# Attention scores: two-part float32r products on 64 contraction rows, the two passes on separate row halves, and weighing in column halves

## The diff under test

q and k are kept as two float32r parts (rounded, and the rest) in place of three bfloat16 parts. Three stacked products (hi*hi, hi*lo, lo*hi) take 48 contraction rows, 50 with the two rows of the maximum, so a group fits into half of the 128 rows: even groups lie on rows 0 to 63, odd ones on rows 64 to 127 of the same tensors. The two passes that run beside each other belong to neighbouring groups, so they use different halves, and TensorE's program takes their products in turn by columns issued. Each group is now worked in two halves of 512 queries; a bank holds several heads where the causal width is narrow, and one reduction or exponential takes them together. A causal mask is now two products of 64 rows in place of one of 128. The exponentials' pass has three PSUM buffers in place of two. In a key tile with several pieces, the weighing of the tile before is issued in two column halves, one in the middle of the tile and one at its end. The loops over groups are written out. In the projections the third part and its steps on ScalarE, VectorE and GpSimd are gone. The feed-forward stage has its intermediate buffers arranged otherwise.

```diff
-Q_PARTS = [0, 0, 1, 1, 0, 2]
-K_PARTS = [0, 1, 0, 1, 2, 0]
-SROWS = HD * len(Q_PARTS)
+HALF = P // 2
+Q_HALVES = [0, 0, 1]
+K_HALVES = [0, 1, 0]
+SROWS = HD * len(Q_HALVES)
 AROWS = SROWS + 2
...
+def load_qk(p, sp, layer, g, q, k):
+    s = g % SLOTS
+    base, rows = s % 2 * HALF, slice(g * GD, (g + 1) * GD)
+    for j in range(len(Q_HALVES)):
+        to = slice(base + j * HD, base + (j + 1) * HD)
+        for c in range(HALVES):
+            sp.dma_start(q[to, c, :, :].bitcast(F32), p.q_scr[layer][Q_HALVES[j], rows, c * CH:(c + 1) * CH].rearrange("(h d) t -> d h t", d=HD)).then_inc(p.qk_in[layer][s], 16)
+        sp.dma_start(k[to, :, :].bitcast(F32), p.k_scr[layer][K_HALVES[j], rows, :].rearrange("(h d) t -> d h t", d=HD)).then_inc(p.qk_in[layer][s], 16)
...
-                def last_part(b, h, u):
-                    k = u % 2
-                    pool.wait_ge(part_done[1], unit(b, h, u) + 1)
-                    nc.gpsimd.tensor_tensor(parts[u][:, 2, :], rest[k][:], parts[u][:, 1, :], ALU.subtract).then_inc(part_done[2], 1)
...
-                def second_part(b, h, u):
-                    k = u % 2
-                    act.wait_ge(rest_done, unit(b, h, u) + 1 + AHEAD)
-                    nc.scalar.copy(parts[u][:, 1, :], rest[k][:]).then_inc(part_done[1], 1)
...
-        s_ps = [p.ps(f"a{layer}_s{j}", [P, CH], ctx) for j in range(2)]
-        o_ps = p.ps(f"a{layer}_o_ps", [P, S], ctx)
+        s_ps = [p.ps(f"a{layer}_s{j}", [P, CH], ctx) for j in range(3)]
+        o_ps = p.ps(f"a{layer}_o_ps", [P, CH], ctx)
...
+        def heads_a_bank(width):
+            return CH // width if width in (P, 2 * P) else 1
...
+        def pieces_of(kt, c):
+            n = heads_a_bank(CH - first_q(kt, c))
+            return [(kt, h, n) for h in range(0, GH, n)]
+        def units_of(c):
+            out = []
+            for qt in range(c * CT, (c + 1) * CT):
+                width = (qt + 1) * P if causal else S
+                n = 1 if width > CH else min(GH, 2 * heads_a_bank(width))
+                out += [(qt, h, n) for h in range(0, GH, n)]
+            return out
...
             @block.tensor
             def _(pe):
+                def mask(ps, base, form, last):
+                    for half in range(2):
+                        cols = slice(half * HALF, P) if form == 0 else slice(0, (half + 1) * HALF)
+                        rows = slice(base, base + HALF)
+                        last = nc.tensor.matmul(ps[:, cols], p.pick[rows, half, :], p.masks[form][rows, half, cols], start=False, stop=half == 1)
+                    return last
+                def score(g, number, qt, h, heads):
+                    q, k, base = pair_of(g)
+                    rows, ps = slice(base, base + SROWS), ring[number % 2]
...
+                            last = nc.tensor.matmul(ps[:, bank, at:at + hi - lo], q[rows, qt // CT, h + i, qt % CT * P:(qt % CT + 1) * P], k[rows, h + i, lo:hi],
+                                                    start=True, stop=not diagonal)
+                            if diagonal:
+                                last = mask(ps[:, bank, at + hi - lo - P:at + hi - lo], base, 0, last)
                     last.then_inc(ring_full, 1)
...
+                def keys_by_queries(g, c, kt, before):
+                    q, k, base = pair_of(g)
+                    rows, lo = slice(base, base + AROWS), first_q(kt, c)
+                    width = CH - lo
+                    pieces = pieces_of(kt, c)
+                    for piece in pieces:
+                        _, h, heads = piece
+                        n = piece_number[g, c, piece]
+                        if before and len(pieces) > 1 and h == GH // 2:
+                            weigh(*before, 0)
+                        for i in range(heads):
+                            yield width
+                            if kt == h == i == 0:
+                                pe.wait_ge(neg_in[c], 32 * (g + 1))
+                            if i == 0 and n >= SB:
+                                pe.wait_ge(exp_done, n - SB + 1)
...
+                            last = nc.tensor.matmul(ps, k[rows, h + i, kt * P:(kt + 1) * P], q[rows, c, h + i, lo:CH],
+                                                    start=True, stop=not diagonal)
+                            if diagonal:
+                                last = mask(ps[:, 0:P], base, 1, last)
+                        last.then_inc(s_full, 1)
...
+                def weigh(g, c, kt, part=None):
+                    j, first = step_number[g, c, kt], first_q(kt, c)
+                    middle = (first + CH) // 2
+                    lo, hi = ((first, CH), (first, middle), (middle, CH))[0 if part is None else part + 1]
+                    pe.wait_ge(exp_done, step_end[g, c, kt])
...
+                def side_by_side(one, other):
+                    had = [0, 0]
+                    work = [one, other]
+                    ahead = [next(one, None), next(other, None)]
+                    while ahead != [None, None]:
+                        n = 0 if ahead[1] is None or (ahead[0] is not None and had[0] <= had[1]) else 1
+                        had[n] += ahead[n]
+                        ahead[n] = next(work[n], None)
...
+                for g, c in halves:
+                    for kt, here in zip(key_tiles(c), ring_of(g, c)):
+                        side_by_side(keys_by_queries(g, c, kt, before), ring_work(g + 1, (g, c), here))
+                        if before:
+                            weigh(*before, 1 if len(pieces_of(kt, c)) > 1 else None)
+                        before = (g, c, kt)
+                weigh(*before)
```

More of the change, by code:

```diff
@@ L91, in build @@
         p.causal = p.sb("causal", [P, 2, P], BF16)
+        p.pick = p.sb("pick", [P, 2, P], BF16)
+        p.masks = [p.sb(f"mask{n}", [P, 2, P], BF16) for n in range(2)]
+        p.ones = p.sb("ones", [2, P])
         p.eps = p.sb("eps", [P, 2])
         p.x_all = p.sb("x_all", [P, B * ST, D])
[L96 to L99, removed]
+        p.qs = [p.sb("q0", Q_SHAPE, F32R)]
+        p.ks = [p.sb("k0", K_SHAPE, F32R)]
+        p.va = [p.sb(f"v{s}", [P, ST, GH, VW]) for s in range(VSETS)]
+        p.qk_in = [[p.sem(f"qk_in{n}_{s}") for s in range(SLOTS)] for n in range(2)]
+        p.v_in = [[p.sem(f"v_in{n}_{s}") for s in range(VSETS)] for n in range(2)]
+        p.ones_in = p.sem("ones_in")
         p.waits_apart = p.sem("waits_apart")
@@ L147, in _, with set_ones @@
             pool.wait_ge(shaped, 4)
+            set_ones(p, pool, p.ks[0], p.ones_in)
+            for j in range(2):
+                for half in range(2):
+                    to, of = slice(j * HALF, (j + 1) * HALF), slice(half * HALF, (half + 1) * HALF)
+                    pool.dma_start(p.pick[to, half, :], p.ident_bf[of, :]).then_inc(p.masks_in, 16)
+                    for form in range(2):
+                        pool.dma_start(p.masks[form][to, half, :], p.causal[of, form, :]).then_inc(p.masks_in, 16)
+def set_ones(p, eng, k, done):
+    for j in range(2):
+        rows = slice(j * HALF + SROWS, j * HALF + AROWS)
+        eng.dma_start(k[rows, :, :].bitcast(F32).rearrange("o h (r c) -> o (h r) c", c=P),
+                      p.ones[:].unsqueeze(1).broadcast_to([2, GH * ST, P])).then_inc(done, 16)
 def wait_apart(p, eng, sem, value):
@@ L159, in rows_in, with load_v @@
     return w.rearrange("(k p) n -> p k n", p=P)
[L162 to L167, removed]
+def load_qk(p, sp, layer, g, q, k):
[6 more added lines that the diff above has]
+        sp.dma_start(k[to, :, :].bitcast(F32), p.k_scr[layer][K_HALVES[j], rows, :].rearrange("(h d) t -> d h t", d=HD)).then_inc(p.qk_in[layer][s], 16)
+def load_v(p, sp, layer, g):
+    s = g % VSETS
     sp.dma_start(p.va[s][:].rearrange("p t h c -> p t (h c)"),
-                 p.v_scr[layer][bass.ds(g, 1), :, :].rearrange("o (t p) c -> p (o t) c", p=P)).then_inc(p.loaded[layer][s], 16)
+                 p.v_scr[layer][g, :, :].rearrange("(t p) c -> p t c", p=P)).then_inc(p.v_in[layer][s], 16)
 def store_v(sp, scr, b, h, vout, stored):
@@ L207, in project_rope @@
         t_sum = [sb(f"tsum{u}", [P, CH]) for u in range(2)]
-        rest = [sb(f"rest{u}", [P, CH]) for u in range(2)]
-        parts = [sb(f"parts{u}", [P, PARTS, CH], BF16) for u in range(2 * KC)]
+        parts = [sb(f"parts{u}", [P, 2, CH], F32R) for u in range(2 * KC)]
         vout = [sb(f"v{h}", [P, CT, H, VW]) for h in range(2)]
@@ L509, in attention @@
-        o_ps = p.ps(f"a{layer}_o_ps", [P, S], ctx)
+        qs, ks = ([first, sb(n, shape, F32R)] for n, first, shape in (("q", p.qs[0], Q_SHAPE), ("k", p.ks[0], K_SHAPE)))
+        probs = [sb(f"p{j}", [P, GH, CH]) for j in range(2)]
+        row_max = [sb(f"rmax{j}", [P, HALVES, GH, CT]) for j in range(2)]
+        neg_max = [sb(f"negmax{c}", [GH * CT, 2, P], F32R) for c in range(HALVES)]
+        o_sb = [sb(f"o{c}", [P, CH]) for c in range(HALVES)]
+        rden = [sb(f"rden{c}", [P, CT * GH]) for c in range(HALVES)]
@@ L538, in attention @@
```

(189 more changed lines are left out.)

358 lines of the change are left out of this document (107 added, 251 removed).

## The computation

```python
x = x + layernorm(attention(layernorm(x)))   # first attention, with rotary embedding, not causal
x = x + layernorm(ffn(layernorm(x)))

def attention(x):
    q, k = rope(x @ q_w.T + q_b), rope(x @ k_w.T + k_b)
    v = x @ v_w.T + v_b
    probs = softmax(q @ k.T * 16 ** -0.5)
    return (probs @ v) @ out_w.T + out_b

def ffn(h0):
    attn = causal_attention(rmsnorm(h0, ln1_w))          # second attention
    mod = 0.1 * tanh(attn @ A)
    h = rmsnorm(h0, ln2_w)
    gate = silu(h @ W_in.T + mod * (h @ A) @ B)
    return h0 + (gate * (h @ W_up.T)) @ W_down.T
```

## The kernel as it stood

| what | value |
|---|---|
| time, median of 3 runs (lowest to highest) | 2221.12 us (2218.8 to 2222.72) |
| span of the profiled execution | 2220.3 us |
| PE busy | 1976.6 us, 89% |
| DVE busy | 1372.9 us, 62% |
| ACT busy | 1177.9 us, 53% |
| POOL busy | 365.9 us, 16% |
| mean granted clock of TensorE | 0.941 |
| 600 to 900 us (first attention): PE, DVE, ACT busy | 289.09, 236.67, 215.38 us of 300 us |
| 1360 to 1760 us (causal attention): PE, DVE, ACT busy | 367.12, 261.96, 241.07 us of 400 us |

### One profiled run, no edit

The page is one execution under the profiler, slowest core; times in us unless marked ns, Lnnn a source line. Parts: engine busy times, 40 slices in busy tenths (PEclk is TensorE's granted clock), DMA queues, the critical chain, the costliest instruction groups (busy, mean ns, idle before and its releaser), DMA issues. The chain is left out here.

```text
span 2220.3 us, 35882 instructions
## 1 busy us (share of the span) xinstructions
PE 1976.6 (89%) x11368; PEld 937.8 (42%) x11384; DVE 1372.9 (62%) x1880; ACT 1177.9 (53%) x2258; POOL 365.9 (16%) x308
## 2 busy tenths in 40 slices
PE   5885999899898999997787499898989997999998
PEld 4771222233232232322454134343434432788887
DVE  5776788688686788860675467565756670333333
ACT  2331477577676777776344056565656665333342
POOL 6553000000000000000233271000000000243442
PEclk9995799899999999999899599999999999999999
DMA  5468033334244233301478825353635332021210
GB/s 179 133 151 172 1 44 44 44 44 58 36 60 64 36 51 44 44 6 33 120 221 210 169 65 71 51 80 44 86 45 73 58 48 62 17 65 38 76 38 20
DMA packets 218446, 161.05 MB, mean 73 GB/s; under 512 B 80224, under 2 KB 188144, under 8 KB 218320
## 3 DMA queue, kind: packets, MB, share of 16 engines
q1 hardware_dynamic: 214736, 151.57, 35.8%
q0 software_dynamic: 1648, 5.13, 0.9%
q10 hardware_dynamic: 1936, 2.50, 0.3%
HBM read 95.71 MB, written 62.91 MB: 71 GB/s over the span
## 5 line engine op out<-in xcount | busy, mean ns | idle before, releaser
L661 DVE TENSOR_REDUCE a_rmax<-a_ring 128x1 f32<-128x1024 f32 (+7 forms) x1024 | 977.8, 987 | 361.7 <-PE a_ring L719 184.6
L628 ACT ACTIVATE a_p<-a_s 128x512 f32<-128x512 f32 (+3 forms) x1792 | 908.1, 550 | 536.8 <-PE a_s L758 283.6
L758 PE MATMUL a_s<-q,k 98*128 98x512 bf16 (+3 forms) x1792 | 574.5, 368 | 70.1 <-issue 39.1
L716 PE MATMUL a_ring<-k,q 96*128 96x512 bf16 (+3 forms) x1792 | 515.0, 380 | 66.0 <-DVEq L693 45.3
L745 PE MATMUL a_o_ps<-a_p,v 128*32 128x512 f32 (+3 forms) x3584 | 444.5, 565 | 3.0 <-issue 3.0
L758 PEld LDWEIGHTS a_s<-q,k 98*128 98x128 bf16 x1792 | 157.2, 98 | 578.4 <-ACT a_p L628 456.9
L716 PEld LDWEIGHTS a_ring<-k,q 96*128 96x128 bf16 x1792 | 171.2, 100 | 285.9 <-DVE a_rmax L661 74.6
L1017 POOL MEMSET f_v<- 128x2048 f32 x2 | 3.6, 1811 | 835.1 <-POOLq L576 835.1
L1509 DVE TENSOR_TENSOR q<-q,g_up_ps 128x512 f32<-128x512 f32 x64 | 43.9, 686 | 127.5 <-PE g_up_ps L1550 127.5
L719 PE MATMUL a_ring<-causal,ident_bf 128*128 128x128 bf16 x512 | 117.5, 230 | 0.0
L745 PEld LDWEIGHTS a_o_ps<-a_p,v 128*32 128x32 f32 x3584 | 71.5, 108 | 108.1 <-issue 96.6
(11 more groups left out here) (176 smaller groups left out, 2228.7 us busy)
## 6 DMA issues: line engine op xcount, KB each, us to landing
q<-q_scr SPq DMA_DIRECT2D x192, 128.0 KB, 6.8
k<-k_scr SPq DMA_DIRECT2D x192, 128.0 KB, 7.2
v<-v_scr SPq DMA_DIRECT2D x32, 512.0 KB, 10.7
v_scr<-r_v SPq DMA_DIRECT2D x32, 256.0 KB, 3.5
att_scr<-a_oout SPq DMA_DIRECT2D x32, 256.0 KB, 9.1
v_scr<-f_v SPq DMA_DIRECT2D x32, 256.0 KB, 3.3
q_scr<-r_parts SPq DMA_DIRECT2D x16, 384.0 KB, 2.6
k_scr<-r_parts SPq DMA_DIRECT2D x16, 384.0 KB, 2.7
```

The source lines that it names most:

```text
L628: nc.scalar.activation(probs[kt % 2][:, h, lo:hi], s_ps[n % 2][:, lo - c * CH:hi - c * CH], ACT.Exp, scale=SCALE).then_inc(exp_done, 1)
L661: nc.vector.tensor_reduce(row_max[s][:, h, qt:qt + 1], ps[:, 0:width], AX.X, ALU.max).then_inc(ring_free, 1)
L716: last = nc.tensor.matmul(ps[:, lo:hi], qa[s][0:SROWS, h, qt * P:(qt + 1) * P], ka[s][0:SROWS, h, lo:hi], start=True, stop=not diagonal)
L758: last = nc.tensor.matmul(s_ps[m % 2][:, lo - c * CH:hi - c * CH], ka[s][0:AROWS, h, kt * P:(kt + 1) * P], qa[s][0:AROWS, h, lo:hi], start ...
```

## Measured

Run time went up by 39.6%.

The changed kernel takes 3099.14 us (median; 3098.64 to 3100.82) against 2221.92 us before: a ratio of 1.396 with a 95% interval of 1.3936 to 1.3983, 877 us slower. Its profiled execution spans 3097.1 us.

A forecast was written before the change was run, and what follows sets the result against it. TensorE was taken to set the pace in both attentions, with VectorE the limit once pairs overlap. 2221 less 110 (first attention), 95 (causal) and 15 us (projections) gave about 2000 us, range 1890 to 2180 us.

The forecast's parts named there:

- the pairs overlap: Both attentions: passes on rows 0 to 63 and 64 to 127, issued in turn, overlap on TensorE.
- TensorE's share of a key tile falls to 2.1 us: Both attentions, per key tile of one column half: with pairs overlapping, TensorE drops from some 2.9 us to about 2.1 us.
- forecast 43: First attention: 43 us a group instead of 50 us; 16 groups save about 110 us.
- forecast 32: Causal attention: 32 us a group instead of 38 us, 95 us saved.
- the forecast had read 38: Causal attention before the change: 12 groups end 38 us apart.
- The rival named: Both attentions: row halves don't overlap, first stays at 50 to 52 us a group; about 2320 us; slower given 0.14.
- 220 us forecast: Whole kernel: savings of about 110 us (first attention), 95 us (causal) and perhaps 15 us (projections).
- eight products at about 1.0 us in pairs: Key tile: four key and four maximum products cost about 1.0 us if overlapped, instead of 2.06 us.
- VectorE's 2.36 us a key tile: Key tile: VectorE's 2.36 us becomes the limit once TensorE's share falls to about 2.1 us.
- 15 us for the projections: Projections: losing a third part and its chain of ScalarE, VectorE and GpSimd saves perhaps 15 us.
- key tile of 2.9 us before: Before the change: TensorE's four key products, four maximum products and one weighing take some 2.9 us a key tile.
- 0.26 us for a bfloat16 product: TensorE: bfloat16 products take 0.26 us, float32r of 512 columns 0.23 us; the type change alone gives nothing.

## Afterwards

### Why the prediction was wrong

The forecast was 2000 us, 10% faster; measured were 3099 us, 40% slower. **The main cause is TensorE's clock.** The change runs both attentions at 1.2 GHz in place of 2.4 GHz, and what takes the clock away is the half weighing in the middle of each key tile, set between products that are only 48 to 50 rows high. With that weighing moved to the end of the tile, whole, and nothing else altered, the kernel took 2174.8 us in place of 3099.1 us, and the granted clock of the first attention rose from 0.50 to 1.00.

**The step that failed** is the one from "the pairs overlap" to "TensorE's share of a key tile falls to 2.1 us". Overlap happened as argued (paired products start within 0.01 us; three pairs and two lone products in a key tile), but all durations of the sum came from stretches at full clock, and the sum took for granted that the new order would be granted it too. It wasn't: a key tile took 4.75 us, a group of the first attention 81.4 us (forecast 43, before 49.5) and one of the causal attention 60.3 us (forecast 32, before 36.2; the forecast had read 38 from 12 of its groups).

**Which part of the order does it** was found by undoing parts one at a time. With the three stacked products standing twice, so that they are 96 to 98 rows high and no longer overlap, in the first attention alone, that stage ran at clock 1.00 with the weighing still split, and the kernel took 2726 us. With two neighbouring groups on the same half, so that half of the groups cannot overlap, the clock stayed at 0.50 and the kernel took 3366 us: the overlap is not to blame. With both column halves issued together at the end of the tile the clock was 1.00 and the time 2180 us: the width of the weighing products is not to blame either. So in the first attention two conditions must meet: low products, and a weighing among them in mid-tile. Two questions are left open. The mid-tile weighing adds a turn and also leaves two products of each tile without a partner, and no run parts these; nor was the height of the products parted from their lying on row halves. A cold start is ruled out as well: 48 extra dense products before the maxima of some groups lifted the clock, and at most some 30 us after them it was at 0.50 again.

TensorE was busy for 96% of the stretch at 0.50, so the busy column doesn't tell which level is granted. The Trainium skill, "TensorE: Matmul & The Clock Gate", Part 1, says that the array has these two levels and that a monitor sets them by how busy the array has been recently. The two levels agree with every trace here; a high busy share in the profile did not bring the upper one. What the chip counts, and why just these two conditions together fall short, stays open.

**The rival named** was that the row halves do not overlap, 2320 us. That didn't happen. The time ended on the other side by a way that was not on the list.

**What the change is worth at full clock** was also put too high. Of the 220 us forecast, 45 us are there with the weighing whole. The first attention takes 46.5 us a group (31 half groups in 720.3 us) and not 43 us. The sum had eight products at about 1.0 us in pairs and TensorE below VectorE's 2.36 us a key tile; measured are 1.67 us for them, 0.28 us of it a wait for an exponential, and with the weighing of 1.00 us 2.67 us a key tile. So VectorE is busy for 85% of a stretch and waits for products the rest. That TensorE's fixed order makes these waits is argued, not tried. The causal attention takes 37.4 us a group (31 half groups in 579.8 us), not 32 us; it has a mean clock of 0.89 and got slower than the 36.2 us before. Sixteen groups of each come to 48 us saved and 19 us lost, 29 us in all; the other 16 us of the 45 us came in the remaining stages, where the forecast had 15 us for the projections.

**Two readings of the forecast** were loose, without deciding it. Its key tile of 2.9 us before is right by starts (600.47 to 603.35 us), but the three durations named for it, 1.03, 1.03 and 1.07 us, add up to 3.13 us, because each holds its latency. For the same reason its 0.26 us for a bfloat16 product is a quarter of a duration; by starts it is 0.22 us, so the 0.23 us of a float32r product is slightly more and not less.

**The split weighing would not have paid at full clock either.** In the 30 us at 2.4 GHz after the extra products a key tile took 2.83 us, against 2.67 us with the weighing whole: two halves apart take 0.57 us each where one piece takes 1.00 us, and the first pair of products after a weighing is 0.33 to 0.34 us from the next, the later ones 0.23 us; and the two lone products of a tile need a place each where a pair shares one. The Trainium skill, "TensorEngine Tiling (Array Packing)", Key Properties, says that a change of the tiling mode drains the array; these distances agree with it.

### What to carry to other kernels

TensorE's clock belongs into the sum: a term read at full clock holds only while the new order of products keeps the clock, and a forecast that packs the array otherwise should price the half clock as a rival of its own. When an engine looks full and everything behind it waits, read the granted clock beside the busy share first. In this kernel the weighing, on column groups, was better issued in one run at the end of a tile than in pieces among products on row halves; elsewhere that is to be tried, with the granted clock read beside the time.

### What the runs showed of the hardware

- Products on rows 0 to 63 and 64 to 127 of float32r start within 0.01 us of each other at either clock, and a run of such pairs goes at 0.23 us a pair of 512 columns at 2.4 GHz.
- At a busy share of 96% the clock stayed at 0.50 from 300 to 1500 us, and one edit of the order lifted it to 1.00 with the work unchanged (the same products, with both halves of the weighing at the end of the tile).
- Even with the weighing whole the causal attention loses the clock in places. Here are two stretches of 40 us of that kernel, in its first execution, the second in its last group, where there are no maximum products left to pair with; and below them two of the last group of its first attention, which has none either:

```profile
1440.00:1480.00 40.00, 39.80 (x267) 22.03 (x268) 17.24 (x19) 16.43 (x30) 0.00 (x0) 0.54 0.35 62
...
1800.00:1840.00 40.00, 40.00 (x188) 17.43 (x180) 0.68 (x2) 16.94 (x31) 0.00 (x0) 0.50 0.02 4
...
955.00:985.00 30.00, 26.90 (x138) 9.51 (x137) 0.68 (x2) 23.31 (x45) 0.00 (x0) 1.00 0.03 6
990.00:995.00 5.00, 5.00 (x22) 1.71 (x20) 0.00 (x0) 2.08 (x4) 0.00 (x0) 0.50 0.00 0
```

  TensorE is busy all of the first two, and still at 0.54 and 0.50; when the kernel was run again the clock was 0.84 and, from 1800 to 1830 us, 0.50. In the first attention the same kind of unpaired products kept 1.00 for 30 us and then lost it; in the second execution, and with the two halves together at the end of the tile, they kept it to the end. So a mid-tile weighing is not the only way to lose the clock, and unpaired low products alone do not always lose it. What starts such a stretch wasn't tried.
